# Windowed attention and a matched convolution: 28 attention steps within bands against 25 steps across bands

**Profile.** The page is one execution under the profiler, slowest core; times in us unless marked ns, Lnnn a source line. Parts: engine busy times, 40 slices in busy tenths (PEclk is TensorE's granted clock), DMA queues, the critical chain, the costliest instruction groups (busy, mean ns, idle before and its releaser), DMA issues.

```text
span 365.8 us, 7513 instructions; the slowest of 8 cores (362.9 to 365.8 us)
## 1 busy us (share of the span) xinstructions
PE 326.0 (89%) x2675; PEld 188.2 (51%) x2675; DVE 276.0 (75%) x646; ACT 268.3 (73%) x790; POOL 247.3 (68%) x283
## 2 busy tenths in 40 slices
PE   4986899899989988699999998899999999997875
PEld 4873566556665655698333343434354435442434
DVE  2796786857687763384999778788898888888773
ACT  1444876658676845307855589999999999999992
POOL 3371787547643646504999805689998999899985
PEclk9998999989999999899999999999999999999998
DMA  6350021203313011002000000000000000000000
GB/s 150 112 116 2 2 47 33 52 25 61 62 25 56 3 32 29 20 13 67 20 2 0 0 0 2 2 0 18 0 14 0 17 1 16 1 15 0 17 1 29
DMA packets 7241, 9.68 MB, mean 26 GB/s; under 512 B 1306, under 2 KB 4516, under 8 KB 7204
## 3 DMA queue, kind: packets, MB, share of 16 engines
q1 hardware_dynamic: 6256, 8.66, 10.6%
q10 hardware_dynamic: 948, 0.55, 0.5%
HBM read 3.69 MB, written 1.06 MB: 13 GB/s over the span
## 4 chain that ended last, share of the span: by engine, by line
PE 46%; ACT 31%; DVE 16%; issue 3%; DMA 2%; SPq 1%; POOL 1%
ACT junk L1261 14%; ACT z_ring L1273 8%; PE ps L425 6%; PE ps L703 5%; PE ps L427 5%; PE ps L426 5%; PE ps L604 4%; PE ps L432 3%; DVE z_ring L1075 3%; PE ps L552 2%; PE ps L588 2%; PE ps L574 2%; ACT big L1158 2%; PE ps L699 2%; DVE big L898 2%
## 5 line engine op out<-in xcount | busy, mean ns | idle before, releaser
L1421 POOL TENSOR_TENSOR acc<-z_ring,acc 128x512 f32<-128x512 f32 x69 | 87.9, 1274 | 15.3 <-ACT z_ring L1273 8.2
L1075 DVE SCALAR_TENSOR_TENSOR z_ring<-ps,ssq,rows_bc 128x256 f32<-128x256 f32 x208 | 86.3, 477 | 1.8
L1261 ACT ACTIVATE junk<-ps 128x256 f16<-128x256 f32 x208 | 81.1, 467 | 0.8 <-PE ps L761 0.5
L1273 ACT ACTIVATE z_ring<-z_ring 128x1024 f32<-128x1024 f32 x51 | 58.9, 1161 | 0.0
L1261 ACT ACTIVATION_READ_ACCUMULATOR junk<-ps 128x1 f32 x208 | 58.1, 292 | 0.0
L1353 POOL TENSOR_TENSOR big<-big,rz 128x512 f32<-128x512 f32 (+1 forms) x28 | 26.2, 936 | 44.5 <-DVE rz L913 44.3
L758 PE MATMUL ps<-big,ot 128*128 128x512 f16 x104 | 39.5, 380 | 7.4 <-DVE z_ring L1075 7.4
L1404 POOL TENSOR_TENSOR z_ring<-w_taps,feat 128x512 f32<-128x512 f32 x20 | 27.1, 1376 | 18.8 <-ACT feat L1195 18.8
L759 PE MATMUL ps<-big,ot 128*128 128x512 f16 x104 | 39.4, 379 | 0.0
L907 DVE TENSOR_TENSOR big<-ps,big 128x256 f16<-128x256 f32 (+1 forms) x28 | 10.9, 390 | 29.5 <-ACT big L1165 29.5
L1158 ACT ACTIVATE big<-ps 64x512 f32<-64x512 f32 x49 | 28.6, 584 | 2.5 <-PE ps L574 2.2
(11 more groups left out here) (208 smaller groups left out, 845.0 us busy)
## 6 DMA issues: line engine op xcount, KB each, us to landing
z_ring<-z_ring SPq DMA_DIRECT2D x6, 256.0 KB, 3.6
res_even<-z_ring SPq DMA_DIRECT2D x4, 256.0 KB, 4.0
out<-out_sb SPq DMA_DIRECT2D x8, 128.0 KB, 2.1
feat<-in_w_qkv SPq DMA_DIRECT2D x1, 768.0 KB, 7.8
w_taps<-taps_apart SPq DMA_DIRECT2D x12, 64.0 KB, 3.2
res_odd<-z_ring SPq DMA_DIRECT2D x3, 256.0 KB, 4.2
x_pix<-in_x ACTq DMA_DIRECT2D x4, 128.0 KB, 4.6
x_pix<-in_x SPq DMA_DIRECT2D x4, 128.0 KB, 5.2
```

The lines of the kernel that those rows point to most:

```text
L1075: last = V.scalar_tensor_tensor(z_ring[:, slot, u, at], ps[:, pair_bank(2 * p + u), at], ssq[:, slot, 2, n:n + 1], rows_bc[:, 0, :], ALU.m ...
L1261: last = A(junk[:, g % 4 * 2 + o, :], ps[:, pair_bank(g), o * C:(o + 1) * C], ACT.Square, accum_out=ssq[:, g // 2 % ZR, 0, n:n + 1])
L1273: A(z, z, ACT.Prelu, alpha=NEG_SLOPE).then_inc(S["l_ready"], 1)
L1421: G.tensor_tensor(acc[:, u, :], *terms, ALU.add).then_inc(S["l_added"], 1)
```

**Timings so far.**

| what | before |
|---|---|
| time, median of 3 runs (lowest to highest) | 367.57 us (367.45 to 368.61) |
| profiled execution: time, span of its slowest core | 367.57 us, 365.8 us |
| busy over the span: TensorE, VectorE, ScalarE, GpSimd | 326.0, 276.0, 268.3, 247.3 us |
| 44.60 to 128.40 us (83.80 us): TensorE, VectorE, ScalarE, GpSimd busy | 80.97, 62.73, 60.02, 50.60 us |
| 128.40 to 153.00 us (24.60 us): the same | 18.29, 10.40, 12.91, 14.69 us |
| 210.00 to 350.00 us (140.00 us): the same | 128.69, 117.04, 137.33, 112.59 us |
| scores of the second band's steps begin at | 44.59, 48.28, 51.66, 54.88 us |
| the output product that follows begins at, lasts | 58.14 us, 2.38 us |

**Computes.**

```
# x: (8, 32, 32, 256)
x = x + window_attention(group_norm(x))      # 8x8 windows, stride 4: 7x7 = 49 windows of 64 tokens, 8 heads of 32
#   qkv = win @ w_qkv.T ; dots = q k^T * scale + row bias ; softmax ; @ v ; @ w_out.T + b ; added back where windows lie
x = x + matched_conv(group_norm(x))
#   per token: cosine match against every row of 32 tokens, argmax in each row, the 32 matched tokens in order,
#   depthwise convolution of 7 taps over them, layer norm, leaky ReLU, mean
```

**Modification.** Steps run over all 49 windows two at a time, so that a step can hold the last window of one band and the first of the next: 25 steps, the last with one window. The q, k and attention buffers become rings of 14 windows, tokens four buffers. Where a step crosses a band border, its value product is made in two halves of 64 rows. The projection chunks are spread by a table over slots, two in some; the first two use two other banks; values of step 0 are made in slot 0; a band's output product stands four slots after its last step. GpSimd's two clearings move ahead of the weight split, behind the first wait that frees one of the buffers. The mixed copies become two DMAs a tile. Cut to its core:

```
-STEPS = [(0, 2), (2, 2), (4, 2), (6, 1)]
-ALL_STEPS = BANDS * NS
-U_RING = 3
+WINDOWS = BANDS * BANDS
+RING_WINDOWS = 2 * BANDS
+ALL_STEPS = (WINDOWS + 1) // 2
+NS = 4
+LAST_BAND_STEP = ALL_STEPS - NS
+U_RING = 4
...
+def windows_of(t):
+    return min(2, WINDOWS - 2 * t)
+def ring_of(t):
+    return slice(2 * t % RING_WINDOWS, 2 * t % RING_WINDOWS + windows_of(t))
+def first_step(band):
+    return BANDS * band // 2
+def last_step(band):
+    return (BANDS * band + BANDS - 1) // 2
+def projected():
+    slots = {0: [(1, 0), (1, 1)], 1: [(1, 2)], 2: [(1, 3)]}
+    for band in range(2, BANDS):
+        chunks = [(band, n) for n in range(NS)]
+        for t in range(last_step(band - 2) + band % 2, first_step(band)):
+            slots[t] = [chunks.pop(0)]
+        slots[first_step(band) - 1] += chunks
+    return slots
+COPIED = PROJECTED | {0: [(1, 0)], 1: [(1, 1)], 2: [(1, 2), (1, 3)]}
+RESULT_SLOT = {(last_step(band) + NS if band < BANDS - 1 else LAST_SLOT): band for band in range(BANDS)}
...
 def projection_bank(use):
-    return PJ_BANK + use % 2 if use < 2 or use >= NS else S_BANK + use % 2
+    return {NS: PT_BANK, NS + 1: AT_BANK}.get(use, PJ_BANK + use % 2)
...
             def scores(t):
...
+                for band in range(BANDS):
+                    if t == first_step(band):
+                        pe.wait_ge(S["pj_copied"], USES[band, NS - 1] + 1 if band else NS)
...
             def project_values(t):
...
+                crosses = n == 2 and 2 * t % BANDS == BANDS - 1
+                if crosses:
+                    b = 2 * t // BANDS + 1
+                    pe.wait_ge(u_staged[b % U_RING], (b // U_RING + 1) * 16)
+                parts = [(0, 1), (1, 1)] if crosses else [(0, n)]
                 for side in range(2):
-                    ins = three(...)
+                    for k, (h, w) in enumerate(((0, w_hi), (0, w_lo), (1, w_hi))):
+                        for first, m in parts:
+                            ins = mm(ps[first * L:(first + m) * L, V_BANK, 0:C], tokens_of(2 * t + first, m, h, side), w[:, side, 2 * C:],
+                                     start=(side == 0 and k == 0), stop=(side == 1 and k == 2))
...
             for t in range(LAST_SLOT + 1):
                 if t < ALL_STEPS:
                     scores(t)
+                if t == 0:
+                    project_values(0)
...
-                if b + 1 < BANDS:
-                    project(b + 1, s, use)
-                if 1 <= t <= ALL_STEPS:
+                for band, n in PROJECTED.get(t, []):
+                    project(band, n, USES[band, n])
+                if 2 <= t <= ALL_STEPS:
                     project_values(t - 1)
...
-                if s == NS - 1 and 1 <= b < BANDS:
-                    project_out(b - 1, result_use(b - 1))
+                if t in RESULT_SLOT and t < LAST_SLOT:
+                    project_out(RESULT_SLOT[t], USES[RESULT_SLOT[t]])
...
             own(G.memset(bias_map[:], 0.0))
+            pool.wait_ge(S["su_max_taken"], 1)
+            G.memset(w_taps[:], 0.0).then_inc(S["su_taps_cleared"], 1)
+            G.memset(res_odd[:], 0.0).then_inc(S["res_cleared"], 1)
             pool.wait_ge(S["gn_coef"], 1)
...
             G.tensor_copy(earlier[:], earlier_in)
-            G.memset(w_taps[:], 0.0).then_inc(S["su_taps_cleared"], 1)
-            G.memset(res_odd[:], 0.0).then_inc(S["res_cleared"], 1)
...
+            def mix_matches(tile):
+                u = tile % 2
+                sp.wait_ge(S["ot_ready"], tile * 2 + 2)
+                sp.dma_start(ot_mix[0:64, u], ot[0:64, u, 2:2 + MIXED, :]).then_inc(ot_mixed[u], 16)
+                sp.dma_start(ot_mix[64:P, u], ot[64:P, u, 0:MIXED, :]).then_inc(ot_mixed[u], 16)
...
-                elif stage == "mix" and tile < 2:
-                    act.wait_ge(S["ot_ready"], tile * 2 + 2)
-                    A(ot_mix[0:64, u], ot[0:64, u, 2:2 + MIXED, :], ACT.Copy)
-                    A(ot_mix[64:P, u], ot[64:P, u, 0:MIXED, :], ACT.Copy).then_inc(S["ot_mixed"], 1)
...
-            def mix(tile):
-                u = tile % 2
-                pool.wait_ge(S["ot_ready"], tile * 2 + 2)
-                own(G.tensor_copy(ot_mix[0:64, u], ot[0:64, u, 2:2 + MIXED, :]))
-                G.tensor_copy(ot_mix[64:P, u], ot[64:P, u, 0:MIXED, :]).then_inc(S["ot_mixed"], 1)
-                pool.wait_ge(S["ot_mixed"], tile + 1)
```

More of the change, by code:

```diff
@@ L52 @@
 TERMS = 32
-NEAR_STAGES = {"sim0": 0, "sim1": 1, "turn": 3, "count": 4, "mix": 6}
+NEAR_STAGES = {"sim0": 0, "sim1": 1, "turn": 3, "count": 4}
 NEAR_BEFORE = 9
-NEAR_FIRST = {7: (0, "sim0"), 9: (0, "sim1"), 11: (0, "turn"), 13: (0, "count"), 16: (0, "mix"), 19: (1, "sim0"), 22: (1, "sim1")}
-NEAR_SECOND = {0: "turn", 2: "count", 4: "mix"}
+NEAR_FIRST = {7: (0, "sim0"), 9: (0, "sim1"), 11: (0, "turn"), 13: (0, "count"), 19: (1, "sim0"), 22: (1, "sim1")}
+NEAR_SECOND = {0: "turn", 2: "count"}
 KEYS_AFTER = [3, 4, 5, 6]
@@ L127, in conv_order, with band_windows, projection_uses @@
     return items
-def projection_use(slot):
-    return NS + min(slot, ALL_STEPS - NS) + max(0, (slot - NS) // NS)
+def windows_of(t):
+    return min(2, WINDOWS - 2 * t)
+def ring_of(t):
+    return slice(2 * t % RING_WINDOWS, 2 * t % RING_WINDOWS + windows_of(t))
+def band_windows(band):
+    return slice(band % 2 * BANDS, band % 2 * BANDS + BANDS)
+def first_step(band):
[10 more added lines that the diff above has]
+    return slots
+PROJECTED = projected()
+COPIED = PROJECTED | {0: [(1, 0)], 1: [(1, 1)], 2: [(1, 2), (1, 3)]}
+RESULT_SLOT = {(last_step(band) + NS if band < BANDS - 1 else LAST_SLOT): band for band in range(BANDS)}
+def projection_uses():
+    use, n = {}, NS
+    for t in range(LAST_SLOT + 1):
+        for what in PROJECTED.get(t, []) + ([RESULT_SLOT[t]] if t in RESULT_SLOT else []):
+            use[what] = n
+            n += 1
+    return use
+USES = projection_uses()
 def first_bank(part, n):
@@ L184, in carve @@
             return big[:, taken[0] - words:taken[0]]
-        q_hi, q_lo = [carve(CH * BANDS * 2 * L).bitcast(F16).rearrange("p (u a j l) -> p u a j l", u=2, a=CH, j=BANDS) for _ in range(2)]
-        k_hi, k_lo = [carve(CH * BW).bitcast(F16).rearrange("p (u a n) -> p u a n", u=2, a=CH) for _ in range(2)]
+        q_hi, q_lo = [carve(CH * BANDS * 2 * L).bitcast(F16).rearrange("p (a j l) -> p a j l", a=CH, j=RING_WINDOWS) for _ in range(2)]
+        k_hi, k_lo = [carve(CH * BW).bitcast(F16).rearrange("p (a n) -> p a n", a=CH) for _ in range(2)]
         prob = carve(3 * 4 * 2 * L).rearrange("p (u n) -> p u n", u=3)
@@ L189, in build @@
         halves = carve(2 * HEADS * L // 2).rearrange("p (u g m) -> p u g m", u=2, m=L // 2)
-        at_hi = carve(CH * BW).bitcast(F16).rearrange("p (u a n) -> p u a n", u=2, a=CH)
-        at_lo = carve(CH * BW).bitcast(F16).rearrange("p (u a n) -> p u a n", u=2, a=CH)
+        at_hi, at_lo = [carve(CH * BW).bitcast(F16).rearrange("p (a n) -> p a n", a=CH) for _ in range(2)]
         z_ring = sb("z_ring", [P, ZR, 2, 2 * C])
@@ L392, in _ @@
                 if b + U_RING < BANDS:
-                    sp.wait_ge(S["v_ready"], (b + 1) * NS)
+                    sp.wait_ge(S["v_ready"], last_step(b) + 1)
                     stage(b + U_RING)
@@ L409, in _ @@
             mix_tokens(slice(2, MIXED), (S["feat_dve"], 2), "f_mixed_rest")
+            def mix_matches(tile):
[3 more added lines that the diff above has]
+                sp.dma_start(ot_mix[64:P, u], ot[64:P, u, 0:MIXED, :]).then_inc(ot_mixed[u], 16)
+            for tile in range(3):
+                mix_matches(tile)
             for t in range(TILES):
+                if 0 < t < TILES - 2:
+                    mix_matches(t + 2)
                 if t < TILES - 1:
@@ L516, in project_first @@
                     at, of = columns(windows, side), slice(n * P, (n + 1) * P)
-                    ins = three(o, w_hi[:, side, of], w_lo[:, side, of], u_in[:, 0, 0, at], u_in[:, 0, 1, at], side == 0, side == 1)
+                    ins = three(o, w_hi[:, side, of], w_lo[:, side, of], u_in[:, 0, 0, at], u_in[:, 1, 0, at], side == 0, side == 1)
                 ins.then_inc(first_signals[part][0], 1)
@@ L525, in project @@
                 pe.wait_ge(S["pj_copied"], use - 1)
-                if b == 1:
-                    pe.wait_ge(S["pf_copied"], min(n + 3, NS))
+                if use == NS + 1:
+                    pe.wait_ge(S["pf_copied"], 1)
                 o = ps[:, projection_bank(use), 0:BW]
@@ L530, in project @@
                     at, of = slice(side * L, side * L + BW), slice(n * P, (n + 1) * P)
-                    ins = three(o, w_hi[:, side, of], w_lo[:, side, of], u_in[:, b % U_RING, 0, at], u_in[:, b % U_RING, 1, at],
+                    ins = three(o, w_hi[:, side, of], w_lo[:, side, of], u_in[:, 0, b % U_RING, at], u_in[:, 1, b % U_RING, at],
                                 side == 0, side == 1)
@@ L535, in scores @@
             def scores(t):
[L536 to L540, removed]
```

(96 more changed lines are left out.)

27 lines of the change are left out of this document (11 added, 16 removed).

**After the run.** The edit saved 1.2% of the run time.

The changed kernel takes 362.90 us (median of six runs, 362.16 to 364.37); the kernel before took 367.57 us in the same comparison (median of five). One more run of the kernel before (395.37 us), and one of four of the last experiment's kernel (388.1 us), were in a slower state and are left out of the ratios. The ratio is 0.9876 with a 95% interval of 0.9859 to 0.9892, which is 4.6 us less (4.0 to 5.2). The forecast was 359.0 us, 8.6 us less.

The account below looks back on a forecast made before the run. TensorE was taken to bound the attention and ScalarE everything from 213 us on. Gains of 1.8 + 1.2 + 2.7 + 1.2 + 1.7 = 8.6 us gave 359.0 us, range 355.0 to 363.5.

Parts of the forecast that it names:

- TensorE sets the pace from the first scores to the last output product.: Attention, 44.6 to 128.4 us: TensorE busy 80.97 of 83.80 us, with the chain of waits running through it.
- Three merges of single-window steps at 0.9 us, 2.7 us.: Attention steps, 28 become 25: shorter scores, sums and turns, less hand-over, make each merge worth about 0.9 us, 2.7 in all.
- a term put at nothing: Steps crossing a band border: twelve value matmuls instead of six, as many as two single steps had, so nothing gained.
- The fifth band's output product would vanish in the last band's slack, 1.2 us gained.: Last band: the fifth band's output product (2.38 us) moves to where TensorE has slack, saving 1.2 us.
- GpSimd's clearings out of VectorE's way, 1.8 us.: Start-up: VectorE begins the q and k remainders about 3 us sooner; projections and ScalarE's copies limit the gain to 1.8 us.
- TensorE's idle 3.56 us before the next band's first projection filled in part, 1.2 us.: Before the next band's first projection: other banks and values one slot sooner fill part of TensorE's idle time, 1.2 us.
- Mixed copies by DMA, 1.7 us.: Convolution: ScalarE's tile 1 copy, two pieces of about 0.84 us, goes to DMA, saving 1.7 us; tile 0's save 0.
- The way to slower: Six band starts: scores wait for the last chunk's two copies, 2 us each, 12 us, time 371 us; slower has chance 0.04.

Follow-up runs that it names:

- the last experiment's kernel: The changed kernel without the middle term of the value product, four matmuls a step instead of six: 364.99 us, ratio 0.9933 to the kernel before.
- the old steps: The kernel before with its 28 steps, only the sooner clearings and the mixed copies by DMA taken over: 366.67 us against 367.40, ratio 0.997.

**Why the prediction had the direction right and missed the size, with TensorE taken for the pace.**

The kernel became faster by 4.6 us, and 8.6 us had been forecast. The main cause of the gain being small is that the two-window steps are paced less by TensorE than by a ring of VectorE and ScalarE work: low half of the attention sums, maxima, subtraction, exponential, two copies of the turned probabilities, copy of the sums, and again the low half. One turn is 3.94 us. With only the low half moved one slot later, which opens the ring, the changed kernel takes 353.96 us instead of 362.90, and its attention 119.15 us instead of 127.80.

That 362.90 us lies within the forecast's 355.0 to 363.5 us is in part luck. With TensorE as the pace, which was the premise, the kernel takes 353.96 us, below that range; and of the terms, the steps gave more than forecast, the last band cost time instead of saving it, and the start-up and the copies gave about half.

- *"TensorE sets the pace from the first scores to the last output product."* This step failed for the changed kernel. It rested on TensorE being busy 80.97 of 83.80 us before, and on a chain that ran through TensorE "step after step"; of those 83.80 us it did so for 63.9. Opening the ring in the kernel before saved 2.9 us. But busy for now is not the limit next: the ring lay just below TensorE's time, at 3.19 to 3.94 us a turn where single windows passed through it, and the change took these short turns away. In the changed kernel 31.9 of 86.94 us of the chain lie on TensorE. Taking the middle term of the value product from TensorE there, about 0.2 us in each of 25 steps, shortened the attention by some 0.9 us of 5.4 on cores of equal granted clock. The Trainium skill, Perfetto Trace Analysis, section "Identifying the Most-Contended Engine", says to work first on the engine of highest occupancy, and warns that for TensorE matmul busy time does not tell how close it is to its limit; one of the two measures that it names instead is the busy time of the weight loads. Here TensorE was busiest by matmuls (79.16 of 86.94 us), and by its weight loads, 51.24 us, it came behind VectorE with 63.95 and ScalarE with 62.55. By this second measure the trace agrees that TensorE was not the engine to work on. Yet with the ring open, where the chain is TensorE's alone, its weight loads took 35.55 of 54.40 us and VectorE 45.26, so there the measure would name the wrong engine. The order of two queues counted, and the chain of waits shows it where the busy shares do not.

- *Three merges of single-window steps at 0.9 us, 2.7 us.* The term was priced by TensorE's rows, which was the wrong engine. From the step with the second band's first full pair of windows to the last band's first step, the time fell from 81.8 us (the kernel of 28 steps) to 77.4 us: 4.4 us, with one window fewer in the stretch. That window stands in the stretch ahead, which at the full granted clock took 16.4 us in both kernels; so at this clock merges and filled start together gave 4.4 us, where 2.7 + 1.2 had been forecast. Where the ring is open in both kernels, the first of these stretches falls from 79.78 to 70.84 us. A part of that is a term put at nothing: the twelve value matmuls of a step that crosses a band border were taken for twice six, but the chain shows 0.78 us for them beside 0.66 us for six, as the halves of 64 rows overlap.

- *The fifth band's output product would vanish in the last band's slack, 1.2 us gained.* Wrong, and the largest miss of the sum. The stretch from the last band's first maxima to the second normalization grew from 31.1 us to 33.4 at the median core, and to 32.66 on the one core where the granted clock stayed at 1.00. The three steps there last 4.54, 3.94 and 3.94 us where they were 3.94, 3.19 and 3.70 (core 0): one is lengthened by the output product, and the next two are full turns, since no single window passes any more. The prediction itself had the last band as a chain of VectorE and ScalarE, but put no price on that chain's longer turns.

- *GpSimd's clearings out of VectorE's way, 1.8 us.* The mechanism was right: without GpSimd's two clearings beside it a VectorE operation on 128x14 elements took 0.22 us instead of 3.30. The size was 1.2 us (from the first turned tokens to the first scores 10.97 us instead of 12.19). The rest was to be bounded by projections and ScalarE's copies; on six of eight cores the chain shows a DMA instead, the one that brings the second part of the first band's tokens, with 3.9 to 4.3 us from its issue to its landing, and the projections behind it. The Trainium skill, SBUF — State Buffer, section "Who interferes with whom", tells of a port pair that VectorE shares with GpSimd; when VectorE runs in a two-port mode, whoever issues first holds the pair for its whole instruction, and the other is blocked. The trace agrees on the blocking, though not on the mode, which no run here shows, and shows more, 3.30 us, across both clearings (1.81 us each) up to their end at 25.04 us.

- *TensorE's idle 3.56 us before the next band's first projection filled in part, 1.2 us.* The gap is gone, but what it gave is a matter of the granted clock. From the first maxima to those of the fifth step the changed kernel took 16.4 us, at 1.00 on all eight cores. Before, the two cores at 1.00 took 16.4 us as well, three at 0.90 took 17.2, and three at 0.81 took 18.1 to 18.3; with the clearings and the copies changed alone, five were at 0.81 and the median was 18.25. The idle 3.56 us stood on every core of both, so it does not alone decide whether the clock falls.

- *Mixed copies by DMA, 1.7 us.* Right in kind, half in size: 1.80 us were won on ScalarE where the copy stood, 0.8 us remained at the end (convolution 152.70 us instead of 153.48; 152.49 with the old steps).

- *The way to slower: scores waiting for the last chunk's copies at band starts.* Such waits are there, but small: on one core 6.8 us for TensorE's scores over six waits, the longest 1.9 us, in the 90 us from 38 to 128. They did not turn the result.

By stages the median core gained 0.8 + 3.7 + 0.8 = 5.3 us; the slowest core's time, which is the metric, fell by 4.6.

**What to carry to other kernels.**

Before steps are merged, add up the longest ring through the engines' queues, at the new size of every piece, beside each engine's own sum: a queue's order makes a dependence as hard as data does. An engine that is 97% busy may stand only a few tenths of a microsecond above the next limit, and a change that lowers its work exposes it. A piece that closes such a ring but whose result is needed later can stand behind the next step's first piece; here that one move, of VectorE's low half of the attention sums, was worth 8.9 us, about twice the whole change. And before a difference between stages is read as work saved, compare cores of equal granted clock: of the attention's 3.7 us, 2.8 remained then.

**What the runs showed of the hardware that was not expected.**

The same attention of the same kernel took 126.6 us on some cores and 131.5 on others, with the granted clock over it 0.987 and 0.935: this was the changed kernel with a third of the value product left out. In stretches at 0.50, matmuls of 448 columns took 0.37 us instead of 0.19. That less work brought the clock down is not shown; only that the slowest core's clock was lower there (0.975 or 0.976 over the whole execution, 0.982 to 1.00 on the changed kernel's cores). With the ring open the clock was 1.00 on all eight cores and their attention agreed within 0.04 us.

Two matmuls to different halves of the output rows overlap: twelve of them took 0.78 us, six full ones 0.66.

One VectorE operation can be held up across two GpSimd operations in a row: three of VectorE, begun within 0.3 us beside two clearings of 1.81 us, all ended at 25.07 us, just after the second clearing at 25.04.
